# One core: TensorE takes one tile of the context per step, and two layer norms are scaled after their matmuls

## The diff under test

In the loop over tiles TensorE does in each step the scores of tile t, the projection of tile t+5 and the values of tile t-1; VectorE, ScalarE and GpSimd take their parts in an order to suit. In the tail the output is copied out of PSUM in two halves. For `ln2` and `ln3` only the mean is taken off before the transposes; the reciprocal deviation is worked out by VectorE behind the copy of hT, spread to 128 rows by a small matmul (`scale_twice`), and applied as the scale of ScalarE's evictions and sigmoids and of the router's weights. The sigmoid table is loaded after the last exponential of `ln3`. The hidden columns are turned and multiplied in seven blocks of up to 128 rows where there were ten of 88; five fillers fewer stand ahead of each layer norm.

```diff
+NBLK = -(-NR * H // P)
+BLOCKS = ((0,), (1,), (2, 3), (4,), (5, 6))
...
-DEQ_AT = [1 + 3 * u if u < EARLY else PIECES0 + 4 + 4 * (u - EARLY) for u in range(LATE)]
+DEQ_AT = [1 + 3 * u if u < EARLY else PIECES0 + 5 + 4 * (u - EARLY) for u in range(LATE)]
...
-        heT = room[0:HC, 3 * NR * H:3 * NR * H + 2 * NR * P].rearrange("p (r s m) -> p r s m", r=NR, s=2)
+        hid_flat = room[:, 2 * NR * H:3 * NR * H]
+        heT = room[:, 3 * NR * H:3 * NR * H + NBLK * P].rearrange("p (k m) -> p k m", k=NBLK)
...
             def load_up(r):
                 sp.dma_start(up_sb[:, :, r], up_w[:, :, r]).then_inc(ready("up_in"), 16)
 
-            def load_down(r):
-                sp.dma_start(dn_sb[:, r], down_w[:, r]).then_inc(ready("down_in"), 16)
+            def load_down(ks):
+                sp.dma_start(dn_sb[:, ks], down_w[:, ks]).then_inc(ready("down_in"), 16)
 
             small = ((bias_t[:], qkv_bias), (bo_sb[:], bo.to_broadcast([N, D])), (gate_sb[:], gate_w),
                      (gb_sb[:], gate_bias.to_broadcast([P, E])), (iota[:], expert_ids))
...
             load(6)
             turn(0)
             load(7)
+            turn(1)
             load(8)
-            turn(1)
             turn(2)
             for c in range(FIRST, T - KEYS):
                 if c + LOADED < T:
...
             for r in range(NR):
                 load_up(r)
             sp.wait_ge(pv_done, T)
-            for r in range(NR):
-                load_down(r)
+            load_down(slice(0, 4))
+            load_down(slice(4, NBLK))
             sp.wait_ge(ready("y"), 1)
             sp.dma_start(out, x_sb[:]).then_inc(ready("out_written"), 16)
             sp.wait_ge(ready("out_written"), 16)
...
             pool.memset(v_sb[:, :, :, VW - 1], 1.0).then_inc(ready("v_ones"), 1)
             pool.wait_ge(ready("eye_in"), 16)
             nc.gpsimd.tensor_copy(ident16[:], ident[:]).then_inc(ready("ident16"), 1)
+            nc.gpsimd.tensor_copy(eye_twice[:], ident[0:N, 0:N].unsqueeze(1).to_broadcast([N, 2, N])).then_inc(
+                ready("eye_twice"), 1)
 
             def dequantise(u, piece):
 
...
                         dequantise(u, c - first)
 
             for c in range(FIRST, LAST + 1):
+                if c + KEYS < T:
+                    keys_low(c + KEYS)
                 if c + SPLIT < T:
                     context_low(c + SPLIT)
-                if c % 2 == 0:
-                    weights(c)
-                if c + KEYS < T:
-                    keys_low(c + KEYS)
-                if c % 2 == 1:
-                    weights(c)
+                weights(c)
             for u in range(LATE, UNITS):
                 for piece in range(len(THIRDS)):
                     dequantise(u, piece)
...
 
             def squares(r):
 
-                if r.i is None and r.c < HEAD:
-                    wait(act, kv_mm, r.count(plus=1))
-                else:
-                    wait(act, v_done, r.count(plus=1))
+                wait(act, kv_mm, r.count(plus=1))
                 wait(act, ss_done, r.count(plus=-1))
                 nc.scalar.activation(k_sq[:, r.slot(2)], ps_kv[r.slot(BANKS)][:, 0:D], ACT.Square).then_inc(sq_done, 1)
 
...
             steps(act, step)
 
             layernorm_act(act, "ln2")
+            act.wait_ge(ready("ln2_dup"), 1)
+            nc.scalar.activation(r_ln2[:], ps[:, 5, D:D + 1], ACT.Copy).then_inc(ready("r_ln2"), 1)
+            act.wait_ge(ready("r_ln2"), 1)
 
             for s in range(2):
                 act.wait_ge(qk_mm, 2 * s + 1)
-                nc.scalar.activation(qk_sb[:, 0, s], ps_qk[0][s], ACT.Copy).then_inc(q_out, 1)
+                nc.scalar.activation(qk_sb[:, 0, s], ps_qk[0][s], ACT.Copy, scale=r_ln2[:]).then_inc(q_out, 1)
                 act.wait_ge(qk_mm, 2 * s + 2)
-                nc.scalar.activation(qk_sb[:, 1, s], ps_qk[1][s], ACT.Copy).then_inc(k_out, 1)
+                nc.scalar.activation(qk_sb[:, 1, s], ps_qk[1][s], ACT.Copy, scale=r_ln2[:]).then_inc(k_out, 1)
             for s in range(2):
                 pairs = slice(2 * s, 2 * s + 2)
                 act.wait_ge(att_shifted, s + 1)
                 nc.scalar.activation(s_p[:, pairs], s_p[:, pairs], ACT.Exp, scale=float(SD) ** -0.5).then_inc(att_exp, 1)
                 act.wait_ge(v_mm, s + 1)
-                nc.scalar.activation(v_tok[:, s * 512:(s + 1) * 512], ps_v[s], ACT.Copy).then_inc(v_out, 1)
+                nc.scalar.activation(v_tok[:, s * 512:(s + 1) * 512], ps_v[s], ACT.Copy, scale=r_ln2[:]).then_inc(v_out, 1)
                 act.wait_ge(pT_mm, s + 1)
                 nc.scalar.activation(pT[:, pairs], ps_pT[s].rearrange("p (i m) -> p i m", m=P),
                                      ACT.Copy).then_inc(pT_out, 1)
             layernorm_act(act, "ln3")
+            nc.scalar.preload_act_table_set("sigmoid_and_others")
+            act.wait_ge(ready("ln3_dup"), 1)
+            nc.scalar.activation(r_ln3[:, 0:1], ps[:, 5, D:D + 1], ACT.Copy).then_inc(ready("r_ln3"), 1)
+            act.wait_ge(ready("r_ln3"), 1)
             act.wait_ge(ready("gate_mm"), 1)
-            nc.scalar.activation(g_sc[:], ps[:, 6, 0:E], ACT.Sigmoid).then_inc(ready("gate_scores"), 1)
+            nc.scalar.activation(g_sc[:], ps[:, 7, 0:E], ACT.Sigmoid, scale=r_ln3[:, 0:1]).then_inc(ready("gate_scores"), 1)
 
             def hidden_out(r):
                 act.wait_ge(hT_mm, r + 1)
-                nc.scalar.activation(heT[:, r], ps[0:HC, r, 0:2 * P].rearrange("p (s m) -> p s m", s=2),
+                k, n = BLOCKS[r][0], len(BLOCKS[r])
+                nc.scalar.activation(heT[:, k:k + n], ps[:, r, 0:n * P].rearrange("p (k m) -> p k m", k=n),
                                      ACT.Copy).then_inc(hT_out, 1)
 
             for r in range(NR):
                 act.wait_ge(up_mm, r + 1)
-                nc.scalar.activation(sig[:, r], ps[:, r, 0:H], ACT.Sigmoid).then_inc(sig_done, 1)
+                nc.scalar.activation(sig[:, r], ps[:, r, 0:H], ACT.Sigmoid, scale=r_ln3[:, 0:1]).then_inc(sig_done, 1)
                 if r >= 2:
                     hidden_out(r - 2)
             for r in range(NR - 2, NR):
...
                                     src.rearrange("p (b c r) -> p b c r", b=NB, c=DC), mv[:, 0:1], rs[:, 3:4],
                                     ALU.subtract, ALU.mult).then_inc(ready(name + "_h"), 1)
 
+        def variance_dve(dve, name, src):
+
+            st = ready(name + "_stats")
+            nc.vector.bn_stats(bn[:], src).then_inc(st, 1)
+            dve.wait_ge(st, 1)
+            nc.vector.bn_aggr(mv[:], bn[:]).then_inc(st, 1)
+            dve.wait_ge(st, 2)
+            nc.vector.tensor_scalar(h_sb[:].rearrange("p (c r b) -> p b c r", c=DC, b=NB),
+                                    src.rearrange("p (b c r) -> p b c r", b=NB, c=DC), mv[:, 0:1], None,
+                                    ALU.subtract).then_inc(ready(name + "_h"), 1)
+
+        def scale_dve(dve, name):
+
+            newton = ready(name + "_newton")
+            nc.vector.tensor_scalar(rs[:, 2:3], mv[:, 1:2], LN_EPS, None, ALU.add).then_inc(newton, 1)
+            dve.wait_ge(newton, 1)
+            dve.wait_ge(ready(name + "_r"), 1)
+            nc.vector.tensor_scalar(rs[:, 3:4], rs[:, 2:3], rs[:, 1:2], rs[:, 1:2], ALU.mult,
+                                    ALU.mult).then_inc(newton, 1)
+            dve.wait_ge(newton, 2)
+            nc.vector.tensor_scalar(rs[:, 2:3], rs[:, 3:4], -0.5, 1.5, ALU.mult, ALU.add).then_inc(newton, 1)
+            dve.wait_ge(newton, 3)
+            nc.vector.tensor_scalar(rs[:, 3:4], rs[:, 2:3], rs[:, 1:2], None, ALU.mult).then_inc(newton, 1)
+
         @block.vector
         def _(dve):
             nc.vector.memset(eps_ln[:], LN_EPS).then_inc(ready("eps_set"), 1)
...
 
             def step(t):
                 r = t.ahead(PROJ)
-                if r.exists():
-                    values_copied(r)
-                if t.ahead(SPLIT).exists():
-                    split_context(t.ahead(SPLIT))
                 if t.ahead(KEYS).exists():
                     keys_scaled(t.ahead(KEYS))
                 if r.exists():
                     keys_summed(r)
+                    values_copied(r)
+                if t.ahead(SPLIT).exists():
+                    split_context(t.ahead(SPLIT))
 
             steps(dve, step)
 
             dve.wait_ge(pv_done, T)
-            nc.vector.tensor_copy(o_sb[:], ps_o).then_inc(ready("o_sb"), 1)
+            for g in range(2):
+                cols = slice(g * 2 * P, (g + 1) * 2 * P)
+                nc.vector.tensor_copy(o_sb[:, cols], ps_o[:, cols]).then_inc(ready("o_sb"), 1)
             dve.wait_ge(ready("oT_cross"), 1)
             nc.vector.reciprocal(o_den[:], ps_oT[:, :, :, VW - 1]).then_inc(ready("o_den"), 1)
             dve.wait_ge(ready("o_den"), 1)
...
             nc.vector.tensor_tensor(x1[:], x_sb[:], o_cat[:].rearrange("p r h d -> p (r h d)"), ALU.add).then_inc(
                 ready("x1"), 1)
             dve.wait_ge(ready("x1"), 1)
```

(107 more changed lines are left out.)

## What the kernel has to compute

```python
def layernorm(x): return (x - mean(x)) / sqrt(var(x) + 1e-5)
def rms(t):       return t * rsqrt(mean(t * t, -1) + 1e-6)

# x: 64 x 256; ctx: 6272 x 256, fp32
def cross(x, ctx, Wq, Wk, Wv):                   # 32 heads of 8
    q = x @ Wq.T
    kv = concat([ctx @ Wk.T, ctx @ Wv.T], -1).reshape(6272, 32, 8, 2)
    q, k, v = rms(heads(q)), rms(kv[..., 0]), kv[..., 1]
    return softmax(q k^T * 8 ** -0.5) @ v

def attn(x, ...):                                # 16 heads of 128, 64 tokens
    w = codes * repeat(scales, 32, axis=0)       # for q, k, v (256 x 2048) and o (2048 x 256)
    q, k, v = x @ wq + bq, x @ wk + bk, x @ wv + bv
    return (softmax(q k^T / sqrt(128)) @ v) @ wo + bo

def ffn(x, ...):                                 # shared expert (352) and 8 experts (176), top 2
    y, g = split(x @ shared_gw.T)
    out = silu(g) * y @ shared_dw.T
    s = sigmoid(x @ gate_w.T)
    w = s at its top 2 of (s + gate_bias), divided by their sum
    for e in range(8):
        g, u = split(x @ up_w[e].T)
        out += (silu(g) * u) @ down_w[e].T * w_e
    return out

x = x + cross(layernorm(x), ctx, ...)
x = x + attn(layernorm(x), ...)
return x + ffn(layernorm(x), ...)
```

## Where the time went without the edit

| what | before |
|---|---|
| median of 3 runs, and their range | 221.26 us, 218.38 to 223.67 |
| the profiled execution, its span | 217.89 us, 215.8 us |
| busy share of the span: TensorE, ScalarE, VectorE, GpSimd | 90%, 66%, 55%, 53% |
| exponential of a tile (line 489) | x49, 1.88 us each, first start 17.0 us, last 162.9 us |
| TensorE waiting for the exponential, before scores (line 860), 20 to 170 us | 6.5 us in 21 waits, longest 1.1 us |
| one expert's down product (line 1066), 8 records in the trace | 1.08 us |
| end of the last matmul, issue of the output | 212.4 us, 213.4 us |

### One profiled run, no edit

How to read it: one execution, slowest core, us unless ns; L and a number is a source line. 1 busy time by engine, 2 the same in 40 slices (tenths; PEclk the granted TensorE clock), 3 DMA queues, 4 the chain that set the end, 5 groups by cost and what they waited for, 6 DMA issues and landing times.

```text
span 215.8 us, 9259 instructions
## 1 busy us (share of the span) xinstructions
PE 194.2 (90%) x3777; PEld 134.5 (62%) x3777; DVE 119.3 (55%) x324; ACT 143.1 (66%) x236; POOL 115.3 (53%) x155
## 2 busy tenths in 40 slices
PE   7986799999999999999999999989698789988993
PEld 2463677777777777777777777777465335463441
DVE  1698366666664766565576766555501713725721
ACT  3467488888888998888888888988964022403230
POOL 4457186677665867676676767675545770000000
PEclk9999699999999999999999999999999999999999
DMA  6579949899999979798788979798999889740000
GB/s 193 153 212 100 196 52 217 193 216 203 179 243 191 224 169 240 179 229 184 197 190 205 216 188 219 182 185 96 186 260 342 282 271 401 206 149 2 0 0 12
DMA packets 68983, 39.74 MB, mean 184 GB/s; under 512 B 54119, under 2 KB 60711, under 8 KB 68959
## 3 DMA queue, kind: packets, MB, share of 16 engines
q1 hardware_dynamic: 68527, 38.95, 79.1%
q10 hardware_dynamic: 432, 0.46, 0.7%
HBM read 26.48 MB, written 0.07 MB: 123 GB/s over the span
## 4 chain that ended last, share of the span: by engine, by line
PE 58%; ACT 23%; DVE 7%; issue 5%; DMA 4%; POOL 1%; ACTq 0%; DVEq 0%
ACT room L489 20%; PE ps L885 11%; PE ps L860 9%; PE ps L886 9%; PE ps L889 9%; PE ps L959 5%; PE ps L1050 3%; PE ps L871 3%; DMA kT<-k 2%; PE ps L1066 2%; PE ps L1010 2%; DMA x_sb<-x 2%; PE ps L968 1%; PE ps L998 1%; PE ps L821 1%
## 5 line engine op out<-in xcount | busy, mean ns | idle before, releaser
L489 ACT ACTIVATE room<-ps 128x2048 f32<-128x2048 f32 x49 | 92.1, 1880 | 20.0 <-PE ps L860 18.9
L381 POOL TENSOR_TENSOR ctx_lo<-ctx_f,ctx_hi 128x256 fp32r<-128x256 f32 x49 | 37.0, 755 | 23.6 <-DVE ctx_hi L626 21.9
L871 PE MATMUL ps<-room,late 128*17 128x128 f32 x1568 | 48.1, 273 | 0.8 <-issue 0.7
L373 POOL TENSOR_TENSOR w_all<-w_all,s_ring 128x344 f32<-128x344 f32 (+1 forms) x48 | 44.3, 932 | 7.5 <-DMA s_ring<-wo_scales 4.3
L388 POOL TENSOR_TENSOR k<-k_n,k 128x256 f16<-128x256 f32 x49 | 33.2, 677 | 28.1 <-DVE k L658 28.1
L871 PEld LDWEIGHTS ps<-room,late 128*17 128x17 f32 x1568 | 40.6, 97 | 2.7 <-issue 0.9
L650 DVE TENSOR_TENSOR k_n<-ps,k_r 128x256 f32<-128x256 f32 x49 | 20.8, 424 | 38.8 <-ACT k_r L483 38.2
L885 PE MATMUL ps<-wkv_hi,ctx_hi 128*128 128x512 f32 x96 | 41.1, 428 | 0.4 <-DVE ctx_hi L626 0.2
L886 PE MATMUL ps<-wkv_lo,ctx_hi 128*128 128x512 f32 x96 | 38.4, 400 | 0.0
L860 PEld LDWEIGHTS ps<-qT,kT 24*128 24x128 f16 x1568 | 15.2, 93 | 26.7 <-issue 19.4
L889 PE MATMUL ps<-wkv_hi,ctx_lo 128*128 128x512 f32 x96 | 30.6, 400 | 0.0
(11 more groups left out here) (118 smaller groups left out, 129.4 us busy)
## 6 DMA issues: line engine op xcount, KB each, us to landing
w_all<-codes SPq DMA_DIRECT2D x32, 256.0 KB, 3.6
ctx_f<-ctx_t SPq DMA_DIRECT2D x48, 128.0 KB, 2.9
up_sb<-up_w SPq DMA_DIRECT2D x5, 704.0 KB, 9.3
s_ring<-scales SPq DMA_DIRECT2D x12, 256.0 KB, 3.8
s_ring<-wo_scales SPq DMA_DIRECT2D x4, 512.0 KB, 4.8
late<-down_w SPq DMA_DIRECT2D x5, 352.0 KB
kT<-k SPq DMA_TRANSPOSE x49, 3.3
wkv_f<-xwkv ACTq DMA_DIRECT2D x1, 256.0 KB, 3.0
```

Of the source, the lines that this page charges most:

```text
L373: done = nc.gpsimd.tensor_tensor(w[:, :, lo:hi], w[:, :, lo:hi], scale[:, :, lo:hi], ALU.mult)
L381: nc.gpsimd.tensor_tensor(ctx_lo[:, t.slot(2)], ctx_f[:, t.slot(4)], ctx_hi[:, t.slot(2)].bitcast(F32), ALU.subtract).then_inc(ctx_lo_done, 1)
L489: nc.scalar.activation(probs[:, t.slot(PROBS)].rearrange("p g n -> p (g n)"), ps[:, 0:RG, :].rearrange("p g n -> p (g n)"), ACT.Exp).then_ ...
L871: last = nc.tensor.matmul(ps_o[CT * j:CT * j + VW, g * P:(g + 1) * P], v_sb[:, t.slot(VALUES), 2 * c + half], probs[:, t.slot(PROBS), 2 * ...
```

## Timing with the edit

Run time went down by 3.1%.

The changed kernel took 211.31 us (median of 10 runs, 210.22 to 213.11) beside 218.12 us for the kernel before on the same chip (10 runs, 217.19 to 223.67). The ratio is 0.969, with a 95% interval of 0.965 to 0.974: faster by 3.1%. The profiled execution took 210.14 us, with a span of 208.3 us.

What follows compares the result with a forecast made beforehand. It took TensorE, not ScalarE, to be the loop's limit. 3 to 4 us from the loop and 4 us from the tail made 8 us off 221.26, or 213.3 us, 80% between 209.0 and 217.5.

Steps and rivals of the forecast that it cites:

- The base of the sum: Whole kernel: the time before the change, 221.26 us, from which 8 us were taken to reach 213.3 us.
- The step on the loop: Loop over 49 tiles: TensorE's new order takes a tile from 2.92 to 2.85 us, gaining 3 to 4 us.
- the wait of 6.5 us: Loop, even steps: TensorE waits for the exponential after two tiles' values, 6.5 us in all; this wait goes.
- The other side named in the prediction: Loop: each change of matmul kind costs 0.1 us more, 3.05 us per tile, adding 5.5 us; kernel ends at 223 us.
- Taking off only the mean before the transposes: Tail, both norms: Newton steps leave both chains and an addition the first, saving about 2.3 and 1.3 us.
- The output copied in halves: End of the tail: the split output copy gives 0.2 us.
- The concern about the router's chain: Experts: VectorE's 2.5 us chain before the second gated product cuts about 1.5 us from fewer down matmuls to 0.3 to 0.7.

## Afterwards

### Why the prediction came out right in time, and wrong in the loop

The prediction was 213.3 us, from 8 us gained: 3 to 4 us by TensorE's new order in the loop and 4 us in the tail. The kernel took 211.3 us, 6.8 us less than before on its chip. The size is near, and that is partly luck: the 3 to 4 us of the loop did not come from the loop's period, and about as much came from a line of the diff that had no term. The base of the sum was high too: 221.26 us was the median of three runs, and ten gave 218.12 us.

**The main cause.** In the two profiled executions, 7.5 us apart in span, the gain has two main parts. About 3.2 us come from the tail: from the last exponential to the output's issue it takes 47.27 us instead of 50.46. The time agrees in direction and roughly in size: in the kernel before with only the exchange named next, putting in the new tail as well took the median from 215.02 to 212.48 us. About 3.6 us come from the start, where the DMA transpose of tile 1's keys is now issued ahead of the context load of tile 8. Before, that transpose was issued at 17.42 us and landed 5.4 us later; TensorE waited 3.1 us for it and then ran from 23 to 26 us at 0.51 of its clock. Now it is issued at 16.10 us and lands 2.7 us later, there is no such wait, the clock stays at full speed, and the exponential of tile 2 starts at 24.40 us instead of 28.02. With this exchange alone in the kernel before, the stall went as well (tile 2 at 24.14 us) and the time fell from 220.06 to 215.02 us, ratio 0.979 (0.970 to 0.988). With the new loop order alone the stall stayed, and the ratio was 0.994 (0.989 to 0.999). In all, the stall stands in three of four traces with the load first and in none of four with the transpose first. The exchange is a one-line move in the DMA queue's order, and the prediction gave it no term. How much of the changed kernel's time it is worth is not shown: see what stays open.

**The step on the loop failed.** It said that one projection and one tile's values between two scores would cover the exponential, that the wait of 6.5 us would go, and that a tile would fall from 2.92 to 2.85 us. The wait went. The tile did not get shorter: tiles 12 to 44 took 2.950 us each before and 2.952 us after, and with the new order alone 2.955 us. The terms were 0.45 us for scores and the exposed start of the projection, 1.45 us for the projection itself and 0.95 us for the values, 2.85 us. The chain shows 0.34 us for the scores, 1.59 to 1.64 us for the projection with its start, and 1.00 us for the values, 2.94 to 2.99 us. So scores and projection, 1.90 us together, were mis-sized by 0.04 to 0.09 us and the values by 0.05 us; and the period of before was 2.95 us on the average and not 2.92. That is little for a tile, but the forecast gain was only 0.07 us. The start explains why the period stayed: six matmuls 0.233 us apart are 1.4 us, but the first, after another kind of matmul, holds the chain for 0.43 to 0.49 us. In pairs that start was paid once for two tiles. So TensorE gave up 4.5 us of waiting for the exponential (34 to 144 us, some 37 tiles) and took on about as much: a projection took 1.50 to 1.53 us in the mean of a pair and takes 1.59 to 1.64 us now, 3.3 to 4.4 us more over 37 tiles, an estimate from these rows. The other side named in the prediction was that each change of kind costs 0.1 us more than read, a loop of 3.05 us per tile and 5.5 us added. The loop went half of that way, to 2.95 us, and since it had been there before, nothing was added.

**What the new loop order does give** is small: with it alone, 0.6%, or 1.3 us. The profile places 0.6 us between tiles 44 and 48, where two tiles' values no longer stand between two scores: the step from tile 46 to tile 47 took 3.19 us before and 2.51 us now.

**The tail was sized well at the norms and not behind them.** Taking off only the mean before the transposes was to save 2.3 and 1.3 us. From the variance to the first matmul it was 3.90 us and is 1.50 us at the first norm, 2.85 us and now 1.43 us at the second: 2.4 and 1.4 us. The output copied in halves gave 0.3 us where 0.2 were expected. Together 4.1 us, where 3.8 us were forecast; but 0.9 us are given back, which leaves 3.2 us of the 4 forecast for the tail. From the first projection to the end of the second attention it takes 21.9 us instead of 21.4; the matmul that spreads the scale stands on the chain with 0.31 us. In the experts, where 0.3 to 0.7 us were to be gained, 0.4 us are lost (13.26 to 13.68 us from the router's matmul to the end of the last down product). The concern about the router's chain was right and too small: it now runs between the first and the second gated product, and TensorE waits 1.35 us for the latter, where the down products in seven larger blocks save 1.2 us (3.75 us on the chain instead of 4.93). Putting the router's chain back in front was not tried, so that this order is the reason rests on the trace.

**The clock.** That TensorE stood still and then ran slow is in the trace of before: 0.17 us busy from 20 to 23 us, then a granted clock of 0.51. This is the lower of two levels, 1.2 instead of 2.4 GHz. The Trainium skill, page "TensorE: Matmul & The Clock Gate", section "What's actually happening", says that the clock is throttled by default and released by activity, and gives these two levels; the trace agrees, since the low clock follows on the standstill and ends at 26 us with TensorE busy. A matmul of the projection held the chain for 0.43 us at the low level and 0.23 us at the full one. Of all executions whose clock is on record, those with the transpose issued first had a mean granted clock of 0.996 or more in 22 of 27; those with the load first in 1 of 44.

**What stays open.** How much of the timed gain is the exchange's. Alone it gave 5.0 us by the medians and 2.1% by the ratio. In the changed kernel, undoing it brought the stall back in the trace (span 211.7 instead of 208.3 us), but the time hardly moved: 212.6 us in four executions, and a ratio to before of 0.966 (0.956 to 0.975) where the whole change had 0.969 and, measured again, 0.973. By these ratios the exchange is worth nothing there, which the traces contradict, and no run puts the two kernels side by side. The new tail alone took 217.8 us, spread from 213.7 to 220.5, too wide to confirm its 3.2 us; the 2.5 us on top of the exchange do, roughly. And why a transpose issued at 17.5 us landed once after 2.9 us and otherwise after more than 5 was not found out; where it was issued first, at about 16 us, it landed after 2.7 us in all four traces. The Trainium skill, page "DMA: Bandwidth & Descriptors", section "Queues, rings and completion order", says that descriptors of one queue are taken in ring order on each DMA engine; that would let a load issued just before hold a transpose up, but no run here separates it from other causes.

### What to carry to other kernels

Price every line of a diff that changes the order in a DMA queue, above all among the first tiles: here one late transfer cost a wait of 3.1 us and, since TensorE stood still meanwhile, a stretch of 3 us at half the clock behind it. A wait that disappears is a gain only if the period falls: compare the period of the stage, and count the start of each group of matmuls at its own price. When a scale is moved behind a matmul, look for the chain that gets it later, since an engine's program order can put a long chain of small operations in front of what TensorE needs next, as here with 1.35 us. And when one part of a change is undone to price it, run the whole change beside it on the same chip: without that, a ratio of 0.966 beside 0.969 could not settle what the traces said.

### What was not expected of the hardware

- The same transpose, issued 17.3 to 17.5 us into the span behind the same load, landed after 5.4, 5.3, 5.1 and, in one execution, 2.9 us. Issued at about 16 us, ahead of that load, it landed after 2.7 us in four traces of four. In the changed kernel the last tile's transpose, issued at 152.49 us, took 5.5 us again.
- The clock also fell in the tail in single executions: to 0.66 from 170 to 175 us with the exchange alone, where the stretch from the last exponential to the output was 51.9 us instead of 50.5, and to 0.68 from 185 to 190 us with the new tail alone, 49.9 us where the changed kernel had 47.3.
- A 128x512 eviction by ScalarE took 0.60 us without a scale per row and 0.69 us with one.
